# A graph layer whose vector step compares message owners first and in its middle

**Trace summary.** How to read it: one execution, slowest core, us unless ns; L and a number is a source line. 1 busy time by engine, 2 the same in 40 slices (tenths; PEclk the granted TensorE clock), 3 DMA queues, 4 the chain that set the end, 5 groups by cost and what they waited for, 6 DMA issues and landing times.

```text
span 692.3 us, 17667 instructions
## 1 busy us (share of the span) xinstructions
PE 615.8 (89%) x3732; PEld 448.4 (65%) x3732; DVE 615.9 (89%) x2905; ACT 545.3 (79%) x1181; POOL 496.9 (72%) x447
## 2 busy tenths in 40 slices
PE   1358999999999999999999999999999999999962
PEld 0136777676676676776676676766766766766752
DVE  4653899999999999999999999999999999998787
ACT  1277998888888888888888888888898888898510
POOL 7777578787787787787787887888787878873100
PEclk9978999999999999999999999999999999999987
DMA  6544556666666676667567666666676676664232
GB/s 147 174 108 103 157 174 205 180 197 185 173 195 193 169 192 195 168 188 205 168 188 200 169 200 188 182 195 177 184 203 170 181 209 174 203 187 136 78 81 97
DMA packets 91988, 119.07 MB, mean 172 GB/s; under 512 B 20250, under 2 KB 65493, under 8 KB 91944
## 3 DMA queue, kind: packets, MB, share of 16 engines
q1 hardware_dynamic: 64436, 43.37, 22.4%
q0 software_dynamic: 12752, 26.57, 19.7%
q10 hardware_dynamic: 14756, 48.66, 18.0%
HBM read 79.63 MB, written 38.70 MB: 171 GB/s over the span
## 4 chain that ended last, share of the span: by engine, by line
DVE 31%; POOL 23%; issue 22%; DMA 8%; PE 8%; ACT 4%; SPq 3%; DVEq 1%; POOLq 0%; ACTq 0%
POOL ends_in L447 22%; DVE y_out L879 8%; DMA ends_in<-in_rows,end_idx 7%; DVE stats L912 6%; DVE stats L902 3%; DVE centred L849 3%; DVE stats L964 3%; DVE stats L963 2%; ACT ends_norm L663 2%; SPq L379 1%; SPq L388 1%; ACT x_norm L663 1%; PE ps_t L562 1%; DMA msg_in<-msgs 1%; PE ps_upd L601 1%
## 5 line engine op out<-in xcount | busy, mean ns | idle before, releaser
L447 POOL DMA_INDIRECT ends_in<-in_rows,end_idx x392 | 382.8, 976 | 112.9 <-issue 104.8
L663 ACT ACTIVATE ends_norm<-ends_in,minus,rstd 128x128 f32<-128x128 f32 x392 | 160.3, 482 | 4.7 <-DVE minus L1016 3.7
L663 ACT ACTIVATE x_norm<-x_in,minus,rstd 128x128 f32<-128x128 f32 x392 | 155.5, 482 | 0.0
L589 PEld LDWEIGHTS ps_hid<-match,msg_in 113*128 113x128 f32 x784 | 99.3, 191 | 80.6 <-DVE match L865 50.9
L470 POOL TENSOR_TENSOR x_beta<-x_in,beta_row 128x1024 f32<-128x1024 f32 x47 | 111.2, 2366 | 41.1 <-DVE match L865 20.8
L879 DVE SCALAR_TENSOR_TENSOR y_out<-centred,rstd,x_beta 128x128 f32<-128x128 f32 x392 | 128.0, 335 | 2.7 <-issue 0.4
L589 PE MATMUL ps_hid<-match,msg_in 113*128 113x128 f32 x784 | 107.8, 280 | 18.7 <-DVE match L865 18.0
L757 ACT ACTIVATE hidden_n<-ps_hid,node_bias 128x512 f32<-128x512 f32 x98 | 67.1, 685 | 61.3 <-PE ps_hid L589 58.1
L912 DVE BATCH_NORM_STATS2 stats<-ps_upd 128x6 f32<-128x128 f32 x392 | 109.8, 289 | 3.7 <-issue 2.6
L601 PE MATMUL ps_upd<-w_out,hidden_n 128*128 128x128 f32 x784 | 106.8, 280 | 6.8 <-DVE centred L849 6.8
L849 DVE SCALAR_TENSOR_TENSOR centred<-ps_upd,y_mean,gamma_row 128x128 f32<-128x128 f32 x392 | 107.4, 339 | 0.0
(11 more groups left out here) (90 smaller groups left out, 778.5 us busy)
## 6 DMA issues: line engine op xcount, KB each, us to landing
out<-y_out ACTq DMA_DIRECT2D x48, 512.0 KB, 2.9
x_in<-in_x_steps ACTq DMA_DIRECT2D x44, 512.0 KB, 4.1
msg_in<-msgs SPq DMA_DIRECT2D x392, 56.4 KB
msgs<-msg SPq DMA_DIRECT2D x49, 258.0 KB, 2.6
ends_in<-in_rows,end_idx POOLq DMA_INDIRECT x392
feat_t<-in_attr SPq DMA_DIRECT2D x25, 128.0 KB
x_in<-in_x_steps SPq DMA_DIRECT2D x5, 512.0 KB, 3.6
feat_t<-coords SPq DMA_DIRECT2D x98, 2.0 KB
```

The source lines that it names most:

```text
L447: nc.gpsimd.indirect_dma_start(out=dst, out_offset=None, in_=rows, in_offset=bass.IndirectOffsetOnAxis(ap=end_idx[s.slot // 2][:, s.slot % ...
L589: last = nc.tensor.matmul(ps_hid[:, cols(j)], msg_in[k.half][0:WINDOW + 1, j, 0:H], match[k.half][0:WINDOW + 1, j, :], start=False, stop=j ...
L663: return nc.scalar.activation(dst, source, function, bias=minus[was][:, c:c + 1], scale=rstd[was][:, c:c + 1])
```

**Starting point.**

| what | us |
|---|---|
| median of 3 runs (lowest, highest) | 696.18 (694.55, 700.77) |
| profiled execution | 694.28 |
| its span | 692.3 |
| DVE busy, of the span | 615.9 (89%) |
| PE busy, of the span | 615.8 (89%) |
| POOL busy, of the span | 496.9 (72%) |
| ACT busy, of the span | 545.3 (79%) |
| 200 to 300 us: DVE, PE, ACT, POOL busy | 94.87, 95.91, 86.27, 78.54 |
| 200 to 500 us: x_beta (L470) runs 24 times, so one step takes | 12.5 |
| first window load issued to the compare that waited for it, three late steps | 4.63, 3.42, 3.46 |

**Task.**

```python
h = jnp.maximum(_layernorm(x, axis=-1), 0.0)
edge_input = concatenate([h[src], h[dst], edge_features, coordination[src][:, None], coordination[dst][:, None]], -1)
messages = silu(edge_input @ mW1 + mb1) @ mW2 + mb2
aggregated = jax.ops.segment_sum(messages, dst, num_segments=n_nodes)
u = silu(concatenate([h, aggregated, coordination[:, None]], -1) @ uW1 + ub1)
upd = u @ uW2 + ub2
return x + layernorm(h + upd) * ln_gamma + ln_beta
```

**Modification.** The first half of the compare goes to the head of VectorE's step. The second half goes behind four pairs of y statistics and outputs and three further outputs; then come the last four y statistics, the sum of the means, the last output and the halved means. No operation is added or taken away, and the branch for the last steps (`late`) is untouched.

```diff
                 else:
-                    for j in range(N_TILES):
+                    match_nodes(0)
+                    for j in range(HALF):
                         y_stat(j)
                         finish(j)
+                    for j in range(HALF, N_TILES - 1):
+                        finish(j)
+                    match_nodes(1)
+                    for j in range(HALF, N_TILES):
+                        y_stat(j)
                     sum_means()
-                    match_nodes(0)
+                    finish(N_TILES - 1)
                     halve_means()
-                    match_nodes(1)
                     for j in range(N_TILES):
                         centre(j)
```

**Estimate beforehand.** VectorE, GpSimd and TensorE were near their limit; VectorE would now wait for windows, 0.4 us more in each of some 40 steps, 16 us. 696 + 16 = 712, a little back: 711 us, range 698 to 724.

**Outcome.** Run time went up by 5.2%.

The changed kernel takes 732.88 us (median, 730.07 to 739.16), the kernel before on the same chip 698.11 us (693.23 to 700.77). The ratio, of the means (734.03 and 697.39), is 1.0525, with a 95% interval from 1.0482 to 1.0569: some 37 us more. The forecast was 711 us, 698 to 724.

A forecast was written before the change was run, and what follows sets the result against it.

The forecast's parts named there:

- The period of the wait: VectorE's steady step: 13.6 us from rstd to landing plus 12.2 us of work, shared by two steps, gives 12.9 us.
- Windows wait: Head of VectorE's step: first four message windows land about 14 us after the rstd, wanted after 12.5 to 13.
- The step from rstd to landing: SyncE's window loads: 13.6 us from rstd to landing, as TensorE no longer waiting brings the messages 0.5 us forward.
- The step length and VectorE's share: Steady step: about 12.5 us long before the change, with 12.2 us of VectorE work in the period.
- GpSimd's wait comes back, gathers run ahead: GpSimd's steady step: at most 0.3 us a step regained from its wait; gathers running ahead take 712 to 711 us.
- The added fill: y_mean's two small VectorE operations lose the compare as filler: about 0.2 us instead of 0.1, 0.2 us a step added.
- The way to the other side: Windows land in time, GpSimd's wait disappears at 0.2 to 0.3 us a step: about 686 us; faster by over 1%, 0.07.

**Why the prediction was right in direction and too small.**

The prediction said: 711 us, slower, because VectorE would stop at the head of its step for message windows that have not landed. Measured: 732.88 us against 698.11 (medians), a ratio of 1.0525 (of the means). So the direction was right and the range (698 to 724) was missed: the sum has 15 of some 37 us. Two steps of it failed. The period of the wait, (13.6 + 12.2) / 2 us, was made of two terms that were both too small; and the rest of the reordering was put at nothing, or at a small gain, where it holds up GpSimd's gathers.

**The main cause.** The change creates two hold-ups of nearly the same price, and each hides the other. One is the wait of the compare's first half, now at the head of the step, for the first four message windows. The other is GpSimd: its gathers are held up while VectorE runs the first compare at the head and then four outputs and the second compare without a break. A two-by-two set of kernels shows it, all against the kernel before. In "windows not awaited" SyncE fills the windows early from fixed rows of an input, so the segment sum is left out; "block broken" puts y statistics between the outputs and the second compare.

| | block as changed | block broken by y statistics |
|---|---|---|
| windows awaited | 1.0525 (732.9 us) | 1.0457 (725.1 us) |
| windows not awaited | 1.0458 (726.6 us) | 1.0158 (705.1 us) |

Taking away either hold-up alone wins back 0.7 points of the ratio, some 5 of the 37 us, which the intervals do not quite separate from nothing; taking away both wins back 3.7 points, some 26 us. Where one goes, the other's wait grows: with windows not awaited the wait for them fell from 12.9 to 0.6 us in 300 us of steady steps, and that for gathers rose from 5.6 to 15.0; with the block broken it was 15.9 and 1.1. In the kernel before, windows that are not awaited change nothing that can be measured (0.9997).

**Windows wait: mechanism right.** The prediction put the landing of the first four windows 14 us after the rstd of the step before and the wait into every other step. The trace has 14.7 us from the rstd done at 396.94 to the compare at 411.61, a wait of 1.15 us there, and no wait for a DMA in the next step. Over 300 us the wait came in 13 of some 22 steps, and not strictly in turn. The first half of the compare moved to the head with nothing else changed made the kernel 3.6% slower (722.9 us), with 21.6 us of waiting for windows in 300 us. The forecast for the whole change was 711 against 696 us, or 2.1%, so this term alone was sized too small; the rest of the reordering brought the 3.6% to 5.25%.

**The step from rstd to landing was shortened without ground.** The sum used 13.6 us in place of 14, as TensorE, no longer waiting for the compare, should bring the messages 0.5 us forward. On average (100 to 600 us) the first window load came 9.47 us after the end of the chain where it had come after 9.65 us: 0.2 us forward. In the 13 steps that waited, the compare started 14.2 us after it. ScalarE, which normalises before it evicts the messages, now waits for VectorE's chain itself, 32.5 us in 300 us of the changed kernel where it had waited 2.3, and SyncE then spends 4 us (402.46 to 406.46) on reading the eight window addresses before the first load. Issuing the first four loads after four addresses gave a ratio of 1.0427 on the change (its interval, 1.0343 to 1.0510, overlaps the change's) and of 0.9965 on the kernel before.

**The step length and VectorE's share were too short.** The prediction took 12.5 us for the step before, from 24 runs of x_beta in 300 us; from first to last start it is 12.80 us. VectorE's work, 12.2 us in the sum, was too small as well: from the compare at 411.61 to the end of `minus` at 424.17 it took 12.56 us, with no wait for a gather in it. With 14.2 and 12.56 the prediction's own formula gives 13.4 us, an estimate from these two readings; the changed step is 13.48 us. The forecast of 0.4 us more a step compares with 0.68 measured.

**"GpSimd's wait comes back, gathers run ahead": the opposite.** The prediction let x_beta start earlier, as the second half of the compare does. But x_beta also waits for the last output of the iteration, which the change moves behind the means. GpSimd waited 14.5 us in 300 us for it, where it had waited 7.5 us for the compare. The place of the last output is the smaller part of that: with it as late but the windows not awaited, GpSimd waited 6.7 us, while with only the first compare at the head, and the last output where it had been, it waited 19.1 us for the second compare. What delays it is VectorE's wait at the head. And the block holds the gathers: their busy time rose from 7.80 to 8.18 us a step, 8.52 us once the windows were not awaited. The clearest case is a kernel with the first half of the compare behind four pairs instead of at the head: no wait for windows at all, and yet 737.4 us (1.0592), since one output, compare, three outputs and compare stood in one run and one gather of 2.61 us fell on it in place of 0.95. Statistics put between those outputs, and nothing else, brought it to 700.1 us (1.0087). The prediction had this at nothing: it looked at when operations run and not at which run back to back.

**The added fill.** The prediction added 0.2 us a step for dependent small operations that lose the compare as filler. Nothing of it is seen there, since the last output now stands between them: from y_sum to the first `centre` VectorE is idle for 0.03 us in a step, before and after. In the traces the loss is at another place: the compare at the head stands bare behind the rstd chain. Where the windows were not awaited it started 0.16, 0.56, 0.17 and 0.07 us after the chain in four steps in turn, 0.24 us on average. With both hold-ups away, this, the gather that meets the compare at the head, and the late last output are what can make up the remaining 1.6%; how it divides among them was not measured. The last output is also late in the kernel of 700.1 us, so unless something else in that kernel gained time it is worth no more than its 0.9%.

**The way to the other side.** The rival that the windows land in time and the kernel comes to 686 us had no part in it. Even with the windows long landed the changed order took 726.6 us.

**What to carry to other kernels.**

Before an operation goes to the head of an engine's step, follow its input back to where it was started: the work in front of it may be what hides a load, here 9.8 us to the first load and 4.6 us from there to the landing. When GpSimd gathers beside a busy VectorE, don't let VectorE operations with two inputs in SBUF follow each other for long: put between them such as read PSUM or only one tensor in SBUF. Here the order of the same operations was worth 5% (1.0592 against 1.0087). And where taking away one cause moves the time by little, look at which wait has grown: two bounds of nearly the same length need a two-by-two test.

**What the runs showed of the hardware.**

A gather that GpSimd issues took 0.94 to 0.96 us by itself. An unbroken run of VectorE operations with two SBUF tensors as inputs held it if the run was well under way when the gather began. The timeline of the changed kernel (start, us) shows a gather beside statistics that read one tensor in SBUF, and then two gathers beside one run of outputs and compare:

```profile
419.50 0.27 DVE L968 BATCH_NORM_STATS2 stats<-ends_in 128x6 f32<-128x128 f32 x1
419.60 0.95 POOL L447 DMA_INDIRECT ends_in<-in_rows,end_idx  x1
419.69 0.27 DVE L969 BATCH_NORM_STATS2 stats<-ends_in 128x6 f32<-128x128 f32 x1
...
440.31 1.12 DVE L879 SCALAR_TENSOR_TENSOR y_out<-centred,rstd,x_beta 128x128 f32<-128x128 f32 x4
440.53 0.95 POOL L447 DMA_INDIRECT ends_in<-in_rows,end_idx  x1 [0.30 <-issue]
441.35 0.74 DVE L865 SCALAR_TENSOR_TENSOR match<-iota_sb,const_sb,msg_in 112x512 f32<-112x512 f32 x1
441.78 1.13 POOL L447 DMA_INDIRECT ends_in<-in_rows,end_idx  x1 [0.30 <-issue]
```

The run lasts from 440.31 to 442.09. The gather that began 0.22 us into it took 0.95 us; the one that began 1.47 us into it ended 0.82 us after the run's end. From 100 to 600 us of the changed kernel this holds throughout: the 31 gathers that began 0.9 us or more into the run of four outputs and compare ended 0.81 to 0.82 us after it (1.09 to 1.61 us in all), and the 16 that began in its first 0.3 us took 0.94 to 1.15 us, though the run lasted 1.8 us. Where one output, compare, three outputs and compare stood in one run the longest gather took 2.73 us. It is not any unbroken run that does it: the eight statistics of gathered rows follow each other too but read one SBUF tensor each, and the 36 gathers of the changed kernel that began in their midst took 0.94 to 0.96 us.

The addition of beta on GpSimd was not touched: its mean is 2,369 ns in the changed kernel and 2,366 ns in the one before. It starts behind VectorE's outputs and compares of the step in both.

Eight reads of window addresses from SBUF into registers cost SyncE 4.0 us (402.46 to 406.46), as much as the issue of the eight loads (3.90 us).
